# Removing the barriers around routed experts, a causal attention stage and a second expert layer

**Trace summary.** One profiled execution on the slowest core, in us unless ns is written; L12 is line 12 of the kernel. 1 busy time (PEld: TensorE's weight loads), 2 busy tenths in 40 slices (PEclk: granted clock), 3 DMA queues, 4 the chain that ended last, 5 costly groups with the idle time before them and its releaser, 6 DMA issues.

```text
span 1377.3 us, 24047 instructions
## 1 busy us (share of the span) xinstructions
PE 1145.9 (83%) x8296; PEld 1052.9 (76%) x8296; DVE 938.2 (68%) x2066; ACT 799.8 (58%) x1579; POOL 650.4 (47%) x581
## 2 busy tenths in 40 slices
PE   3889899898859999999948560999999999999920
PEld 2688778787648888888837450999999999999920
DVE  6667877876436666666347564678878788787848
ACT  3745666552325565555436520777787877778724
POOL 3434443333235666665424664354554544545347
PEclk8559998899979999999978775899999999999965
DMA  6543333211065666666369990233332333333256
GB/s 224 167 164 112 137 122 120 108 54 39 24 209 166 176 175 174 176 172 180 48 200 266 229 194 11 54 59 52 56 55 52 59 52 55 55 52 59 39 158 223
DMA packets 142313, 162.79 MB, mean 118 GB/s; under 512 B 29457, under 2 KB 122897, under 8 KB 140145
## 3 DMA queue, kind: packets, MB, share of 16 engines
q1 hardware_dynamic: 113120, 124.97, 29.8%
q0 software_dynamic: 27968, 35.48, 15.5%
q10 hardware_dynamic: 1104, 0.82, 0.2%
HBM read 117.36 MB, written 43.86 MB: 117 GB/s over the span
## 4 chain that ended last, share of the span: by engine, by line
PE 62%; DVE 13%; DMA 7%; issue 7%; ACT 5%; POOL 4%; POOLq 1%; SPq 1%; ACTq 0%; DVEq 0%
PE quad L1929 15%; PE pb L1948 12%; PE quad L1191 11%; PE pb L1206 6%; PE pb L354 4%; PE quad L300 4%; DMA c3T<-in_ctxT 4%; PE pb L368 3%; POOL dSL L1803 2%; DVE Dm L522 1%; PE pb L266 1%; ACT Dm L838 1%; POOLq L2230 1%; PE pb L1176 1%; PE quad L1910 1%
## 5 line engine op out<-in xcount | busy, mean ns | idle before, releaser
L1993 DVE TENSOR_TENSOR wl<-W,wh 128x1024 fp32r<-128x1024 f32 x156 | 188.4, 1228 | 86.4 <-ACT gl L2068 57.6
L2100 POOL DMA_INDIRECT dOUT<-y,es x71 | 135.3, 1905 | 219.8 <-DVE y L2025 210.1
L1948 PE MATMUL pb<-wh,hh 128*128 128x256 f32 x568 | 164.0, 289 | 0.0
L1948 PE MATMUL pb<-wh,hl 128*128 128x256 f32 x568 | 160.5, 283 | 0.0
L1948 PE MATMUL pb<-wl,hh 128*128 128x256 f32 x568 | 160.5, 283 | 0.0
L1332 POOL DMA_INDIRECT dACC<-ye,idxJ x64 | 100.6, 1572 | 103.6 <-ACT ye L1295 54.4
L2042 ACT CAST wh<-W 128x1024 fp32r x117 | 121.9, 1049 | 41.0 <-issue 29.1
L2068 ACT ACTIVATE gl<-quad,b1c 128x256 f32<-128x256 f32 (+1 forms) x312 | 124.7, 450 | 20.0 <-PE quad L1929 18.7
L1929 PE MATMUL quad<-xh,wh 128*128 128x256 f32 (+1 forms) x624 | 126.1, 284 | 6.7 <-ACT hh L2073 5.2
L1929 PE MATMUL quad<-xh,wl 128*128 128x256 f32 (+1 forms) x624 | 125.6, 283 | 0.0
L1929 PE MATMUL quad<-xl,wh 128*128 128x256 f32 (+1 forms) x624 | 125.6, 283 | 0.0
(11 more groups left out here) (282 smaller groups left out, 3202.7 us busy)
## 6 DMA issues: line engine op xcount, KB each, us to landing
MB<-dM SPq DMA_DIRECT2D x16, 1024.0 KB, 5.7
W<-in_W SPq DMA_DIRECT2D x16, 1024.0 KB, 10.8
wraw<-in_Wg SPq DMA_DIRECT2D x16, 512.0 KB, 6.5
wraw<-in_Wu SPq DMA_DIRECT2D x16, 512.0 KB, 8.0
wraw<-in_Wd SPq DMA_DIRECT2D x16, 512.0 KB, 5.3
b2c<-in_b SPq DMA_DIRECT2D x39, 128.0 KB, 3.2
xp<-in_x SPq DMA_DIRECT2D x16, 256.0 KB, 5.5
cT<-in_ctxT SPq DMA_DIRECT2D x16, 256.0 KB, 5.2
```

Of the source, the lines that this page charges most:

```text
L1948: ins = pe.matmul(bank.t[:, 0:256], a_[s][:, c, 128 * tt:128 * tt + 128], b_[n % 3][:, 256 * c:256 * c + 256], start=half == 0 and m == 0, ...
L1993: v.tensor_tensor(w_dst(wl[n % 3], kind), w_src(expert(i), kind, half), w_dst(wh[n % 3], kind), ALU.subtract).then_inc(*v_t.up("w", n))
L2100: g.indirect_dma_start(out=dOUT[:, :], out_offset=bass.IndirectOffsetOnAxis(ap=es[i % 6][:, tt, 1:2].bitcast(U32), axis=0), in_=y1[i % 2][ ...
```

**Timings so far.**

| what | us |
|---|---|
| measured, median of 3 (1367.33 to 1369.45) | 1369.33 |
| the profiled execution: own time / span | 1379.14 / 1377.3 |
| TensorE busy in the span | 1145.9 |
| DMA busy share and rate, 690 to 800 us (third stage) | 0.90, 234 GB/s |
| the same, 835 to 860 us | 0.06, 10 GB/s |
| the 64 slot writes on GpSimd: median of one; first and last start | 0.96; 743.1 and 842.4 |
| the last of the expert lists (idxJ) written on VectorE | 377.4 |
| second expert layer, 880 to 1310 us: TensorE clock | 1.00 |
| indirect add of 128 rows into the second layer's sum, GpSimd, mean of 71 | 1.905 |
| final stage 1340 to 1360: VectorE busy; DMA share, rate | 19.45 of 20; 1.02, 345 GB/s |

**Reference program.**

```
x = x + mlstm(layernorm(x), ctx, ctx)             # 16 sequences of 256 tokens, width 256, 8 heads
h = layernorm(x)
x = x + experts16(h) + shared(h)                  # each of 16 experts picks 512 of 4096 tokens: gelu(h Wg) * (h Wu) Wd
Q = layernorm(x);  S = tril(ctx ctx^T)            # per sequence
x = x + Q + S Q
z = layernorm(x)
out = layernorm(z + top2(z)) * gamma + beta       # 8 experts, hidden 1024, two per token, softmax of the two logits
x = x + out
```

**Change tried.** The barrier stays only between the routed experts and the third stage; the other three are taken out, and waits on the data stand in their place. SBUF is laid out anew, so that what the next stage writes first lies on buffers that are done with early.

- First seam: the first experts' weights are loaded from step 17 of the attention on; they are split before the last shared-FFN sums; the rows of the first expert are gathered as soon as the lists are there, with a semaphore for each block of 128.
- Third stage: the W2 loads go to other steps, the last three behind the last pair; slots have three buffers; x3 is stored in `out` itself.
- Second expert layer: its first weights and entries wait for their data only, the slot entries are loaded two visits ahead of the biases, and GpSimd adds beta to `out` in 16 accumulating DMAs of 256 rows.
- Final stage: all of z is loaded up front, statistics are taken for 512 rows at a time, the first ten blocks are added into `out` by accumulating DMAs, the last six by VectorE.

```diff
@@ attention
+                if s == 17:
+                    sp.wait_ge(*v_tail.of(15, "Ht"))
+                    for x in range(2):
+                        for m in range(3 - x):
+                            expert_w_in(sp, x, m)
...
@@ routed experts
-                pe.wait_ge(*ga_ld[x % 2].of(x))
+                pe.wait_ge(*(ga_ld[x % 2].of(x) if x else g0_ld[bp].of()))
...
-            w_low(0, 0)
+            for m in range(3):
+                w_low(0, m)
+            for tt in range(4):
+                sum_down(v, 7, tt)
             for bp in range(4):
                 x_low(0, bp)
-            w_low(0, 1)
-            w_low(0, 2)
...
+            g.wait_ge(*v_rt.of("idx", 1))
+            for s in H_st:
+                g.wait_ge(*s.all())
             gather(0)
             gather(1)
...
+        def sum_down(v, p, tt):
+            v.wait_ge(*pe_ffn.of("dn", p, tt))
+            if p:
+                v.wait_ge(*acc_st[tt].of(p - 1))
+            v.tensor_tensor(ys[tt][:, :], misc.of("dn", p, tt)[:, 0:256], x1[(2 * p + tt // 2) % 6][:, tt % 2, :],
+                            ALU.add).then_inc(*v_ffn.up("ys", p, tt))
+        def expert_w_in(sp, x, m):
+            ring_ = len(wraw[m])
+            if x >= ring_:
+                sp.wait_ge(*v_ex.of("w", x - ring_, m))
+            sp.dma_start(wraw[m][x % ring_][:, :].rearrange("p (k f) -> p k f", k=4 if m == 2 else 2),
+                         A[("Wg", "Wu", "Wd")[m]][x].rearrange("(k p) f -> p k f", p=128)
+                         ).then_inc(*ew_ld[m][x % ring_].up(x, by=16))
@@ third stage
-        en = M4.ring("en", 2, [128, 4, 2, 2])
+        en = M4.ring("en", 3, [128, 4, 2, 2])
-        sx_st = ring("slots_written", 2)
+        sx_st = ring("slots_written", 3)
...
+            W2_AT = {1: (0,), 2: (1,), 3: (2,), PAIRS - 2: (3,), PAIRS - 1: (4,), PAIRS: range(5, E1)}
...
-                    sp.dma_start(by_chunk(dX3[pair_rows(j), :]), x2[j % 4][:, :, :]).then_inc(*x3_st[j % 4].up(j, by=16))
+                    sp.dma_start(by_chunk(out[pair_rows(j), :]), x2[j % 4][:, :, :]).then_inc(*x3_st[j % 4].up(j, by=16))
...
-                if at(i) is not None:
-                    sp.dma_start(W2[:, i, :, :], A["W2"][i].rearrange("(k p) f -> p k f", p=128)).then_inc(*w2_ld.up(i, by=16))
+                for x in W2_AT.get(i, ()):
+                    sp.dma_start(W2[:, x, :, :], A["W2"][x].rearrange("(k p) f -> p k f", p=128)).then_inc(*w2_ld.up(x, by=16))
@@ second expert layer
+            for s in (w1_ld, *x3_st, *z_st):
+                a.wait_ge(*s.all())
+            a.wait_ge(*v_r3.of("part tiles"))
             w_high(0)
...
+                if 0 <= i - 4 < B:
+                    g.dma_start(by_chunk(out[rows(i - 4), :]), bet[:, :].unsqueeze(1).to_broadcast([128, 2, D]), accum_op=ALU.add
+                                ).then_inc(*beta_st.up(i - 4, by=16))
...
+            for s in sx_st:
+                sp.wait_ge(*s.all())
+            sp.wait_ge(*v_r3.of("part tiles"))
+            for i in range(VISITS + 2):
+                if i < VISITS:
+                    entries(i)
+                if i >= 2:
+                    biases(i - 2)
@@ final stage
+            def add(b):
+                g.wait_ge(*v_f.of("g", b))
+                g.dma_start(by_chunk(out[rows(b), :]), nc_[b // 2 % 4][:, chunks(b), :], accum_op=ALU.add
+                            ).then_inc(*out_ad[b % 8].up(b, by=16))
...
+            sp.wait_ge(*sy_st.all())
             for b in range(B):
...
+                sp.dma_start(zc[b // 2][:, chunks(b), :], by_chunk(dOUT[rows(b), :])).then_inc(*fz_ld[b].up(by=16))
+            sp.wait_ge(*beta_st.all())
+            for b in range(ADDED, B):
+                sp.dma_start(xc[(b - ADDED) // 2][:, chunks(b), :], by_chunk(out[rows(b), :])).then_inc(*fx_ld[(b - ADDED) // 2].up(b, by=16))
@@ programs, on each engine
-                if n < 4:
-                    end_of_stage(v, n + 1)
+                if n == 1:
+                    end_of_stage(v, 1)
```

More of the change, by code:

```diff
@@ L162, in build @@
         rth, rtl = rthl[:, :, 0, :], rthl[:, :, 1, :]
+        pint = M1.sb("pint", [128, 2], I32)
+        epsc = M1.sb("epsc", [128, 1])
         wsh = M1.sb("wsh", [128, 3, 1024], FR)
         wsl = M1.sb("wsl", [128, 3, 1024], FR)
[L165 to L173, removed]
         Hh = M1.ring("hTh", 2, [128, 2, 512], FR)
         Hl = M1.ring("hTl", 2, [128, 2, 512], FR)
[L176 to L190, removed]
         gs = M1.ring("gs", 2, [128, 512])
         gf = M1.sb("gf", [128, 512])
-        hhs = M1.sb("hhs", [128, 4, 512], FR)
-        hls = M1.sb("hls", [128, 4, 512], FR)
         ys = M1.ring("ys", 4, [128, D])
@@ L201, in build @@
         bof = M1.sb("bof", [128, 1])
+        lgt = M1.ring("lgt", 2, [128, 2, 2, 8, E0])
+        xp = M1.ring("xp", 4, [128, 2, D])
+        xr = M1.ring("xr", 2, [128, 2, D])
+        cb = M1.ring("cb", 2, [128, 2, D])
+        V = M1.ring("V1", 2, [128, 2, NH, 33])
+        cT = M1.ring("cT", 8, [128, 2, S])
+        wV = M1.ring("wV", 2, [128, NH, 33])
+        KV = M1.ring("KV", 2, [128, 2, 4, 33])
+        Oo = M1.ring("Oo", 2, [128, 2, NH, 33])
+        qT = M1.ring("qT", 8, [128, 2, S])
+        MB = M1.ring("MB", 2, [128, NH, S])
+        Dm = M1.ring("Dm", 2, [128, 2, NH, 128])
+        h1 = M1.ring("hh1", 2, [128, 2, D])
+        cols = M1.ring("cols", 2, [128, 6, 128])
+        x1 = M1.ring("x1", 6, [128, 2, D])
+        Ht = M1.ring("Ht", 2, [128, 2, D])
+        qsm = M1.ring("qsm", 2, [128, 2, 16])
+        tsm = M1.ring("tsm", 2, [128, 2, 2, 16])
+        nn = M1.ring("nn", 2, [128, 2, 2, NH])
+        r_ig, r_z, r_e, r_l, r_cs, r_a, r_M, r_ee, r_wf = (
+            M1.sb(n, [128, S]) for n in ("igr", "zr", "er", "lr", "csr", "ar", "Mr", "eer", "wfr"))
+        r_t, r_nM = r_e, r_l
+        hhs = M1.sb("hhs", [128, 4, 512], FR)
+        hls = M1.sb("hls", [128, 4, 512], FR)
         gw_ld, small_ld, ws_ld, rw_ld = sig("gate_w_loaded"), sig("small_loaded"), sig("shared_w_loaded"), sig("router_w_loaded")
@@ L425, in pe_stage1 @@
                         up(p, 3, 1)
+                    if s == 18:
+                        picks_transposed(1)
                     if q is not None:
@@ L611, in add_down @@
             def add_down(p, tt):
[L612 to L616, removed]
+                sum_down(v, p, tt)
             def route_max(r):
@@ L716, in dve_stage1 @@
                         split_h(y)
+                    if s == 18:
+                        route_rounds(1, range(2, 3))
                     if p is not None:
@@ L721, in dve_stage1 @@
                     if s == 18:
[L722 removed]
+                        route_rounds(1, range(3, 4))
                     if x is not None:
@@ L1165, in build @@
         yb_ex = in_turn(banks[6:8])
+        g0_ld = ring("first_x_gathered", 4)
         BPS = ((0,), (1,), (2, 3), ())
@@ L1296, in scaled @@
                              ).then_inc(*a_ex.up("y", x, tt))
-            w_high(0, 0)
+            for m in range(3):
+                w_high(0, m)
             for bp in range(4):
                 x_high(0, bp)
-            w_high(0, 1)
-            w_high(0, 2)
             for x in range(E0 + 1):
@@ L1344, in pool_stage2 @@
                 g.wait_ge(*s.all())
+        def expert_w_in(sp, x, m):
[5 more added lines that the diff above has]
+                         ).then_inc(*ew_ld[m][x % ring_].up(x, by=16))
         def sp_stage2(sp):
             def w_load(x, m):
[L1349 to L1358, removed]
+                expert_w_in(sp, x, m)
+            w_load(1, 2)
             for x in range(E0):
@@ L1384, in build @@
         M4 = Mem()
+        x2 = M4.ring("x2", 4, [128, 4, D])
+        c3T = M4.ring("c3T", 2, [128, 2, 512])
+        S3 = M4.ring("S3", 4, [128, 3, 128])
+        z3 = M4.ring("z3", 3, [128, 4, D])
         w1r = M4.sb("w1r", [128, 2, E1])
@@ L1802, in slots_out @@
                 for k in range(2):
-                    g.indirect_dma_start(out=dSL[:, :], out_offset=bass.IndirectOffsetOnAxis(ap=po[p % 2][:, c, k:k + 1], axis=0),
-                                         in_=en[p % 2][:, c, k, :], in_offset=None).then_inc(*sx_st[p % 2].up(p, by=16))
+                    g.indirect_dma_start(out=dSL[:, :], out_offset=bass.IndirectOffsetOnAxis(ap=po[p % 3][:, c, k:k + 1], axis=0),
+                                         in_=en[p % 3][:, c, k, :], in_offset=None).then_inc(*sx_st[p % 3].up(p, by=16))
             rsqrt(xsm[0], "x", 0)
@@ L1851, in sp_stage3 @@
                     x_in(i + 3)
-                if at(i) is not None:
-                    sp.dma_start(W2[:, i, :, :], A["W2"][i].rearrange("(k p) f -> p k f", p=128)).then_inc(*w2_ld.up(i, by=16))
-            for s in (w1_ld, w2_ld, *x3_st, *z_st):
+                for x in W2_AT.get(i, ()):
+                    sp.dma_start(W2[:, x, :, :], A["W2"][x].rearrange("(k p) f -> p k f", p=128)).then_inc(*w2_ld.up(x, by=16))
```

(154 more changed lines are left out.)

73 lines of the change are left out of this document (20 added, 53 removed).

**Effect.** The edit saved 2.5% of the run time.

The changed kernel took 1337.76 us (median of 4 runs, 1337.25 to 1339.61) against 1369.39 us for the kernel before on the same chip: 0.9745 of it, 95% interval 0.9721 to 0.9769. Measured again beside other kernels on another chip it took 1341.08 us against 1370.07 us, 0.9781 (0.9748 to 0.9814). So it is faster by 29 to 32 us by the medians; forecast were 44, with a range of 1309 to 1344 us that holds both times.

The account below looks back on a forecast made before the run. TensorE was taken to bound the routed experts and the second expert layer, standing idle at three seams around them. Savings of 14, 21 and 9 us sum to 44 off 1369.33, giving 1325 us, between 1309 and 1344.

Parts of the forecast that it names:

- The first seam: Between last shared product and first expert product: gathers ahead of the barrier save 12 us, clock and split weights 2: 14.
- The 4 us: First seam: with rows gathered at about 378, only transposing and splitting remain after the shared products, some 4 us.
- The 2 us: First seam: about 2 us more saved because the clock does not fall and the first weights are split already.
- The third stage: Third stage and start of the second expert layer: moved W2 loads, third slot buffer and removed barrier save together 21 us.
- 6 us for the barrier: Seam before second expert layer: without the barrier's 5.28 us and with entries loaded before biases, TensorE starts about 6 us earlier.
- The other 15 us: Third stage: 8 us counted for three MB of W2 moved behind the last pair, 7.46 us for the third slot buffer.
- The 7.46 us of the buffer's wait: Third stage: a third slot buffer removes the wait of 7.46 us.
- The second expert layer: Second expert layer: it stays at TensorE's pace, with no saving counted.
- The fear: Second expert layer: 16 beta additions holding GpSimd 2 x 1.905 us each cost 61 us, about 1386 us; chance of slower 0.04.
- The final stage: Final stage: barrier's 4.38 us and part of first load's 5.79 go, fewer VectorE additions give 4 more: 9 in all.

**Why the prediction was right in direction and two fifths too large.**

**The main cause.** TensorE's waits at three seams between stages, and inside the third stage, got shorter, and that is the gain. Counted from a point in the attention up to which both programs are the same, the traces give 1041.6 and 1036.3 us to the end for the kernel before and 1006.4 and 1004.0 us for the changed one, 33.8 us less on average. Of this the first seam is 14.4 us, the third stage with the second seam 9.5 us, the final stage 11.2 us, and the second expert layer took 1.2 us more. Undoing them one at a time bears it out: with the first seam as before the kernel took 1354.14 us and with the final stage as before 1351.33 us, against 1341.08 us on a chip where the kernel before took 1370.07 (it took 1372.45 on theirs). The times moved by 29 to 32 us, 1369.39 to 1337.76 in the first comparison; the forecast was 44 us, 1325. The range, 1309 to 1344 us, was wide enough to hold that; two of the three stretches came out near their forecast, and the third stage gave less than half of its own.

**The first seam: the size was right, partly for other reasons.** The forecast was 14 us: rows gathered at 378 so that only some 4 us of transposing and splitting stay behind the last shared product, and 2 us because the clock does not fall. The 4 us are there: from the start of the last shared matmul to the first expert product the traces show 16.7 and 16.9 us before and 4.4 and 4.3 us after, which gives 12.4. The 2 us are not: from the first expert product to the first product of its down projection the way grew from 18.1 and 18.2 us to 21.0 and 21.7. Two things stand behind that. The second expert's rows come late: TensorE transposes them after the first quarter of the first expert's work, and the last of their gathers lands just ahead of these transposes, at 385.84 and 391.15, after TensorE has waited 2.3 and 3.8 us; before, these rows were there (400.20 and 398.32) by the time the first expert product started (401.60 and 400.07). While they are under way, four weight loads of 2.5 MB in all run too; that these slow them was not tried. And the clock falls after all: TensorE's granted clock was 0.66 from 380 to 385 and 0.69 from 385 to 390 in the first trace, where TensorE had worked in short pieces with waits between them since 375, and 0.50 from 390 to 395 in the second, behind the 3.8 us. Another part was overlooked and pays for the loss: TensorE transposes the picked lists of the router late in the attention. Before, these transposes stood ahead of the last product of the shared FFN's hidden layer and held TensorE for 2.2 us, waiting for the lists; the change puts them behind, where they wait 0.3 us. With the order of the router's work on VectorE that goes along with it, the last shared product starts 37.1 us after the common point instead of 42.1 and 39.9, and it runs 6.6 us to its last matmul instead of 7.1 and 8.3. That the sum still met the forecast of 14 us is luck: a loss that was not foreseen and a gain that was not foreseen came out alike.

**The third stage: the failed step.** The forecast counted 8 us for W2 loads moved out of the crowded steps, and 7.46 us for a third slot buffer, on top of 6 us for the barrier. The seam gave some 4 of its 6 us: from the start of the last slot write to the first transposed rows it is 19.8 and 19.4 us before, 16.4 and 15.1 after, and putting the barrier back alone lengthens the stage by 2 to 4 us. The other 15 us came out near nothing. With the old W2 placement and two slot buffers, and the barrier still out, the stage and its seam took 159.8 us, against 162.6 and 161.3 with the change, and the kernel 1342.11 us.

Two mistakes are in those 15 us. The first is adding up savings behind one limit. GpSimd issues 64 slot writes of 0.96 us with 0.3 us behind each, and between them computes powers of a variance (for the layer norms) at 1.05 us each; from the first to the last write it has 88 us of its own to do, and the kernel before needed 100 and 97 us for it. No transfer that gets out of the way can give more than the 9 to 12 us between, and the two edits that were meant to give them did not. The 7.46 us of the buffer's wait were no time to be saved: VectorE waited there, while GpSimd issued the next pair's writes without a break. All that GpSimd sat idle for what VectorE then had to finish is this row of the write's line in the kernel before (us, times):

```profile
  DVE top L1686: 0.3, 1
```

With two buffers put back that wait is 10.8 us long and costs GpSimd 0.9 us. With half of the writes left out the stage fell to 145.9 us and the kernel to 1327.15 us, and the DMA engines moved 245 GB/s in place of 202: what bounds the changed stage from its first slots on is the issuing of transfers on GpSimd, and not the DMA engines, although their share reads 1.01 over that stretch. The second is that a load moved is not a load removed. Without a W2 load in its first step the stage reaches its first slot write about 1.5 us sooner (52.6 instead of 54.1 us after the last add), but three MB queue behind the last pair, and the last slots land 7.51 and 5.74 us after their issue, where the kernel before took 4.59 and 3.97.

The Trainium skill says of this in "Perfetto Trace Analysis", section "DMA Instruction — SWDGE (GPSIMD)", that such an instruction's profiled time ends when the descriptors are generated and not when the data have moved. The trace agrees: 0.96 us on GpSimd, and a median of 8.6 us from issue to landing in the changed kernel. The Trainium skill's page, in its section "What 'DMA-bound' means", names the issuing engine's sequencer as a limit of its own beside the DMA engines; here the run with half of the writes shows it.

What stays open: 4 to 7 us of the third stage's gain belong neither to the barrier nor to these two edits; from the first to the last slot write the kernel before took 99.2 and 96.3 us, and with both edits undone it was 92.2. In both traces of the kernel before GpSimd waits 4.5 or 4.6 us once for the statistics of a late pair, in none of the changed kernels with all writes more than 2.6 us. The chain of the kernel before leads from that wait back to the last load of the transposed context:

```profile
771.70 16.03 DMA c3T<-in_ctxT
...
800.71 1.06 POOL zsm L1795
```

This load took 16.0 and 16.8 us to land in the two traces of the kernel before, and TensorE waited 6.6 and 7.0 us for it; in the five traces of changed kernels with all writes that have its landing it took 11.1 to 13.2 us. So here a transfer did cost time. Why it is slower there, with the W2 loads in the same steps as in the run with them put back, is not shown. Storing x3 in the output is not the reason, as the run with the final stage and its own x3 tensor put back has 162.6 us. The memory layout of that stage, and the loads of gamma and beta now at its end, were not tried by themselves.

**The second expert layer: as forecast, no change to speak of.** The fear was that 16 beta additions of 256 rows hold GpSimd 3.8 us each and starve TensorE. They hold it 1.38 us each; the layer took 456.0 and 454.1 us with them, 454.2 us with them taken out, 453.9 before.

**The final stage: a little better than forecast.** The forecast was 9 us. It went from 61.3 and 59.9 to 49.4 and 49.5 us, 11.2 less: 4.4 us from TensorE's last product to the first statistics (14.2 to 9.8) and 6.7 us in the stage itself, where 4 were counted. The loads of z run at 318 to 385 GB/s, and VectorE works off 512 rows in 4.2 us, where 256 rows took it 2.47, with the addition of x3 then still its own. Barrier, loads and additions were put back together only, so the shares of each are read from the traces and not shown by a run.

**What the two profiled spans hid.** They differ by 39.8 us. The changed kernel's first trace was 4.6 us ahead of the kernel before before any instruction of the change had run. The granted clock had been at its lower level for less of the attention there: its mean over the first 319 us is 0.87, against 0.84 in the second trace. Traced again, the same kernel reached that point at 336.6 us, level with the kernel before (335.7 and 335.0).

**What to carry to other kernels.**

Before savings are added up for a stage, add up for each engine the work that it must issue itself, gaps included: in this third stage 88 of 94.6 us of GpSimd were filled, and neither a spare buffer nor an emptier queue could give more than what was left. A barrier is worth what it keeps from starting early, not its own length: the first one here hid 12 us of gathers and splits behind a drain, while at the second the entries had to wait for the slots in any case and it was worth 2 to 4 of its 5.3 us. A stage that starts earlier also asks for its next data earlier: the second expert's rows, in time before, held TensorE for 2.3 and 3.8 us. Align two traces at a point where the programs are still the same before their differences are read.

**What the runs showed of the hardware that was not expected.**

- The same attention code reached the same matmul between 331.1 and 336.6 us, in nine traces. The mean granted clock of the first 319 us goes with it: 0.87 at 331.1 us, 0.86 at 332.5 and 335.0, 0.84 in the other six. Windows from 270 to 330 us (the column ahead of the DMA share is the granted clock), of the changed kernel's first trace:

```profile
270.00:330.00 60.00, 53.94 (x437) 47.80 (x436) 44.39 (x118) 24.55 (x59) 21.99 (x26) 0.97 0.16 51
```

and of its second:

```profile
270.00:330.00 60.00, 55.23 (x413) 48.65 (x412) 42.14 (x115) 25.15 (x60) 22.68 (x26) 0.91 0.14 45
```

The first gets through 437 matmuls in the window and the second through 413. The clock is at 2.4 GHz where the column reads 1.00 and at half of that where it reads 0.50; the program is the same, and what tipped it is not in the traces.

- The clock and one gather made the first expert dear or cheap. In the changed kernel the clock was 0.66 and 0.69 in the two windows from 380 to 390 us, and the way to the first down projection 21.0 us; with only the second barrier put back, which comes much later, it was 0.66 and 1.00, and the way 18.3 us. Of the 2.7 us between them 1.8 are busy time of TensorE (18.4 and 16.6) and 0.9 the wait for the second expert's rows (2.3 and 1.4):

```profile
380.00:385.00 5.00, 4.46 (x12) 3.03 (x12) 0.28 (x2) 0.60 (x1) 3.78 (x5) 0.66 0.81 244
385.00:390.00 5.00, 3.76 (x19) 3.17 (x20) 3.53 (x5) 2.54 (x4) 1.04 (x2) 1.00 1.03 366
```

- An accumulating DMA of 256 whole rows occupies GpSimd for less time than an indirect one of 128: 1.38 us for a beta addition and 1.29 us for an addition in the final stage, against 1.88 us for an indirect add in the second layer.
